# GpSimd instead of VectorE scales the exponentials by the inverse row sums

## What was changed

The multiply of `probabilities` leaves VectorE's list and goes into GpSimd's. VectorE keeps the sum and the inverse (`row_sums`); both are written to one of two buffers, and the sum waits for the multiply of two pairs earlier. In GpSimd's turn the four multiplies stand between the root, the residual copy and the four `combine` steps, whose order relative to the residual copy changes: `combine(d, 0)` now comes ahead of it.

```diff
-        rowmax, rowsum, rowinv = sb("rowmax", [128, HEADS]), sb("rowsum", [128, HEADS]), sb("rowinv", [128, HEADS])
+        rowmax = sb("rowmax", [128, HEADS])
+        rowsum = [sb(f"rowsum{n}", [128, HEADS]) for n in range(2)]
+        rowinv = [sb(f"rowinv{n}", [128, HEADS]) for n in range(2)]
...
-            def probabilities(i, p):
+            def row_sums(i, p):
                 n = i * PAIRS + p
                 b = prob[p]
                 dve.wait_ge(exp_done, n + 1)
-                nc.vector.tensor_reduce(rowsum[:, :], b[:, :, 0:N], AX.X, ALU.add).then_inc(sum_done, 1)
+                if not (isinstance(i, int) and i == 0 and p < 2):
+                    dve.wait_ge(probs_done, n - 1)
+                nc.vector.tensor_reduce(rowsum[p % 2][:, :], b[:, :, 0:N], AX.X, ALU.add).then_inc(sum_done, 1)
                 dve.wait_ge(sum_done, n + 1)
-                nc.vector.reciprocal(rowinv[:, :], rowsum[:, :]).then_inc(inv_done, 1)
-                dve.wait_ge(inv_done, n + 1)
-                nc.vector.tensor_tensor(b[:, :, 0:N], b[:, :, 0:N],
-                                        rowinv.rearrange("p (h o) -> p h o", o=1).broadcast_to([128, HEADS, N]),
-                                        ALU.mult).then_inc(probs_done, 1)
+                nc.vector.reciprocal(rowinv[p % 2][:, :], rowsum[p % 2][:, :]).then_inc(inv_done, 1)
...
@@ VectorE's turn: probabilities(d + 2, p) becomes row_sums(d + 2, p) at the same four places
...
+            def probabilities(i, p):
+                n = i * PAIRS + p
+                b = prob[p]
+                pool.wait_ge(inv_done, n + 1)
+                nc.gpsimd.tensor_tensor(b[:, :, 0:N], b[:, :, 0:N],
+                                        rowinv[p % 2].rearrange("p (h o) -> p h o", o=1).broadcast_to([128, HEADS, N]),
+                                        ALU.mult).then_inc(probs_done, 1)
...
@@ GpSimd's turn
             def turn(d):
+                attended = valid(d + 2)
+                if attended:
+                    probabilities(d + 2, 0)
                 if valid(d + 1):
                     root(mv2, ve2, rs2, 1, mean2, var2, rstd2, d + 1)
                     copied(pool, Uses(d), "y")
+                if attended:
+                    probabilities(d + 2, 1)
+                if valid(d):
+                    combine(d, 0)
                 if valid(d + 2):
                     pool.wait_ge(xr_loaded, (d + 3) * 4 * 16)
                     residual_copy(d + 2)
                 if valid(d):
-                    for e in range(E):
-                        combine(d, e)
+                    combine(d, 1)
+                if attended:
+                    probabilities(d + 2, 2)
+                if valid(d):
+                    combine(d, 2)
+                if attended:
+                    probabilities(d + 2, 3)
+                if valid(d):
+                    combine(d, 3)
                 if valid(d + 4):
                     root(mv1, ve1, rs1, 0, mean1, var1, rstd1, d + 4)
```

More of the change, by code:

```diff
@@ L936, in turn @@
                 if attended:
-                    probabilities(d + 2, 0)
+                    row_sums(d + 2, 0)
                 if up:
@@ L940, in turn @@
                 if attended:
-                    probabilities(d + 2, 1)
+                    row_sums(d + 2, 1)
                 if up:
@@ L951, in turn @@
                 if attended:
-                    probabilities(d + 2, 2)
+                    row_sums(d + 2, 2)
                     outputs_copy(d + 2, 1)
@@ L957, in turn @@
                     logits(d + 2, 3)
-                    probabilities(d + 2, 3)
+                    row_sums(d + 2, 3)
                     outputs_copy(d + 2, 2)
```

## The program it belongs to

```python
# attention, on the layer-normed and rolled x; N = 49 tokens in a window
q, k, v = split(x @ w_qkv.T)
dots = einsum('bhwid,bhwjd->bhwij', q, k) * scale + pos_emb[...] + mask
attn = softmax(dots, axis=-1)
out = einsum('bhwij,bhwjd->bhwid', attn, v) @ w_out.T + b_out
x = x + roll_back(out)
# experts, on the layer-normed tokens t
masked = top-2 of softmax(t @ gate_w + gate_b), renormalised
h = gelu(einsum('bsd,edh->ebsh', t, w1) + b1)
y = einsum('ebsh,ehd->ebsd', h, w2) + b2
t = t + einsum('bse,ebsd->bsd', masked, y)
```

## Baseline

| | |
|---|---|
| median of three runs | 5065.81 us |
| span of the profiled execution | 5062.2 us |
| TensorE matmuls (PE) busy | 4959.3 us, 98% |
| VectorE (DVE) busy | 3722.3 us, 74% |
| ScalarE (ACT) busy | 3005.8 us, 59% |
| GpSimd (POOL) busy | 2047.3 us, 40% |
| chain that ended last | PE 85%, ACT 11%, issue 2%, DVE 1% |

### Its profile

How to read it: one execution, slowest core, us unless ns; L and a number is a source line. 1 busy time by engine, 2 the same in 40 slices (tenths; PEclk the granted TensorE clock), 3 DMA queues, 4 the chain that set the end, 5 groups by cost and what they waited for, 6 DMA issues and landing times.

```text
span 5062.2 us, 143904 instructions
## 1 busy us (share of the span) xinstructions
PE 4959.3 (98%) x52484; PEld 3863.2 (76%) x52484; DVE 3722.3 (74%) x9895; ACT 3005.8 (59%) x6016; POOL 2047.3 (40%) x2444
## 2 busy tenths in 40 slices
PE   6999999999999999999999999999999999999998
PEld 5777777777777777777777777777777777777777
DVE  7777777777777777777777777777777777777775
ACT  3665556655665566556655665566656655566555
POOL 2433443344334433443344334443344334433444
PEclk9999999999999999999999999999999999999999
DMA  1111111111111111111111111111111111111110
GB/s 44 30 26 26 26 30 26 26 26 27 29 26 26 25 31 25 27 25 31 25 27 26 31 25 26 26 30 26 26 26 30 26 26 26 29 27 26 26 27 16
DMA packets 233620, 137.59 MB, mean 27 GB/s; under 512 B 183595, under 2 KB 233499, under 8 KB 233596
## 3 DMA queue, kind: packets, MB, share of 16 engines
q1 hardware_dynamic: 230744, 135.68, 11.3%
q10 hardware_dynamic: 2852, 1.58, 0.1%
HBM read 40.80 MB, written 19.27 MB: 12 GB/s over the span
## 4 chain that ended last, share of the span: by engine, by line
PE 85%; ACT 11%; issue 2%; DVE 1%; DMA 0%; POOL 0%; SPq 0%; POOLq 0%; DVEq 0%
PE mm L477 24%; PE mm L378 19%; PE ps_s L415 16%; ACT vd L614 8%; PE mm L442 8%; PE mm L426 7%; PE mm L451 6%; PE mm L385 3%; ACT hT L670 3%; PE mm L400 2%; DMA kd<-k 0%; SPq L304 0%; DVE prob L766 0%; DVE rowmax L773 0%; DVE prob L775 0%
## 5 line engine op out<-in xcount | busy, mean ns | idle before, releaser
L477 PE MATMUL mm<-w2s,hT 128*112 128x96 f32 x12288 | 1298.3, 263 | 2.8 <-ACT yb L614 2.7
L477 PEld LDWEIGHTS mm<-w2s,hT 128*112 128x112 f32 x12288 | 1258.2, 178 | 48.1 <-issue 39.5
L670 ACT ACTIVATE hT<-mm,drop 128x392 f32<-128x392 f32 x1536 | 824.5, 587 | 286.3 <-PE mm L378 275.3
L980 POOL TENSOR_TENSOR ve<-mv,eps 112x4 f32<-112x4 f32 x256 | 51.7, 202 | 2111.8 <-DVE mv L745 2111.7
L766 DVE SCALAR_TENSOR_TENSOR prob<-ps_s,score_scale,bias 128x392 f32<-128x392 f32 (+1 forms) x1024 | 488.1, 518 | 473.1 <-PE ps_s L415 466.1
L415 PE MATMUL ps_s<-kd,q 128*64 128x196 f32 x6144 | 821.4, 337 | 11.1 <-DVE prob L766 2.2
L991 POOL TENSOR_TENSOR biased<-yb,b2s 112x384 f32<-112x384 f32 x512 | 509.5, 995 | 782.5 <-ACT yb L614 782.5
L614 ACT ACTIVATE probT<-mm 128x392 f32<-128x392 f32 (+1 forms) x1024 | 369.3, 413 | 644.4 <-PE mm L426 644.4
L614 ACT ACTIVATE yb<-mm 112x384 f32<-112x384 f32 x512 | 251.3, 491 | 819.8 <-PE mm L477 819.8
L415 PEld LDWEIGHTS ps_s<-kd,q 128*64 128x64 f32 x6144 | 575.7, 135 | 185.5 <-issue 98.3
L378 PE MATMUL mm<-tT_high,w_high 97*128 97x392 f16 x1536 | 516.6, 336 | 43.7 <-ACT vd L614 42.0
(11 more groups left out here) (124 smaller groups left out, 8405.8 us busy)
## 6 DMA issues: line engine op xcount, KB each, us to landing
kd<-k SPq DMA_DIRECT2D x512, 147.0 KB, 2.9
x_in<-in_x SPq DMA_DIRECT2D x384, 42.0 KB
xr<-in_x SPq DMA_DIRECT2D x384, 42.0 KB
out<-acc SPq DMA_DIRECT2D x384, 42.0 KB
x_in<-in_x SPq DMA_DIRECT2D x128, 21.0 KB
xr<-in_x SPq DMA_DIRECT2D x128, 21.0 KB
out<-acc SPq DMA_DIRECT2D x128, 21.0 KB
w1s<-in_w ACTq DMA_DIRECT2D x1, 576.0 KB
```

Of the source, the lines that this page charges most:

```text
L477: ins = nc.tensor.matmul(ps_h[0:TP, t * C:(t + 1) * C], hT[:, e * EC + j, t * TP:(t + 1) * TP], w2s[:, e * EC + j, :], start=(j == 0), sto ...
L670: done(u, f"up{n}", nc.scalar.activation(hT[:, n, 0:T], ps[:, 0:T], ACT.Gelu, scale=drop[:, 1:2]))
```

## Expected

TensorE, busy for 98% of the span, was taken to bound the kernel. A release 0.55 us late plus about 0.1 us of slower normalising made 0.65 us x 128 strips = 83 us, so 5149 us, range 5100 to 5205 us.

## On the chip

Slower: a run takes 0.56% more time than it did.

The changed kernel took 5093.54 us (median of four runs, 5090.34 to 5096.57) against 5064.07 us for the kernel before, measured beside it: a ratio of 1.0056, 95% interval 1.0042 to 1.0071. It is slower by 29.5 us. The prediction said slower, but 5149 us with a range from 5100 us to 5205 us, so the size was wrong.

What follows compares the result with a forecast made beforehand.

Steps and rivals of the forecast that it cites:

- The wait for the last multiply: Last pair of a strip: its multiply on GpSimd would end near 3568.75 and release TensorE 0.55 us late.
- The step that failed first: GpSimd multiply over 588 elements, scaled from 0.94 us for a 384-element gate multiply: estimated at 1.44 us.
- the hand-over from VectorE: Between VectorE's inverse and GpSimd's multiply in the last pair's chain: 0.05 us to hand over.
- The step that failed second: After the last pair's delay: no later TensorE idle time gives it back, so 0.65 us counts in each of 128 strips.
- The third term: Ahead of the gate product: slower normalising beside a fuller GpSimd could add about 0.1 us.
- A smaller step: Second and third pairs queue behind GpSimd work, close to their transposes; a wait at the third is contained in the fourth's.

## Afterwards

### Why the direction was right and the size wrong

The prediction said: TensorE bounds the kernel, so VectorE's relief brings nothing; the last pair's multiply, at the end of a chain that runs back to back from TensorE's gate product, becomes longer by more than TensorE's slack (the time by which a result could come later without TensorE waiting) and delays it in every turn (a turn of the loop works off one strip and took 39.05 us); 0.65 us a turn over 128 turns, 83 us. The time is 29.5 us above that of before.

**The wait for the last multiply came as forecast.** The main cause of the slowdown is the last of the four multiplies of a strip. On GpSimd it takes 1.18 us where VectorE took 0.77 us, it reaches its end 0.46 us later after its inverse, and TensorE had about 0.13 us to spare (the multiply ended 0.19 us before the transposes began, and 0.06 us pass between the two even where TensorE waits for it); it now starts these transposes about 0.3 us late in every turn. With this one multiply put back on VectorE and the other three left on GpSimd the kernel took 5064.6 us, as long as the kernel before (5068.7 us beside it). With it left on GpSimd but cut to half its heads, 0.68 us long, it took 5062.7 us (5067.1 us beside it). With it alone on GpSimd the loss was all there and more (5107.2 us; in its loop the multiply started 0.09 us later after the inverse, about 12 us in all, behind waiting code that only this test has).

**The step that failed first: the length of the multiply, "0.94 x 588/384 = 1.44 us".** It measured 1.18 us, 0.26 us less, 33 us over 128 turns. Against it, the hand-over from VectorE took 0.08 us and not the 0.05 us assumed. Two faults went into the length. The mean of the kernel's gate multiply, 941 ns, contained executions of up to 1.25 us beside VectorE work; the undisturbed ones took 0.83 us, as the timeline of the kernel before showed. And a fixed part was scaled with the elements: a 4-element GpSimd addition takes 0.20 us. From 0.83 and 0.20 us one gets 0.20 + 0.63 x 588/384 = 1.16 us, and the halved multiply confirms that there is such a part: 0.68 us for half, 1.18 us for the whole, so 0.18 us are fixed. The Trainium skill, in GPSIMD Engine Reference, section "Engine selection", puts GpSimd at about twice VectorE's time for two-input elementwise work. For this multiply, whose second input is one number to each 49 elements, the trace has 1.53 times (1.183 over 0.773 us), and the measurement decides.

**The step that failed second: "TensorE has no idle time later in the turn that gives this back".** It had 0.14 us on average, 17 us over the kernel. Before the change TensorE stood in front of the next strip's first scores until the copy of the keys had landed. A TensorE that arrives 0.34 us later finds them there and is only 0.2 us late afterwards. With two thirds of that copy left out the kernel before took 4866.2 instead of 4881.1 us over 125 turns, and the kernel after gained nothing (4909.0 against 4906.8 us). The wait had been missed because the profile names a releaser for only 0.6 us of it, while two lines of the timeline show it: 0.43 us from matmul to matmul, in one turn, where other such places have 0.26. The larger wait that the profile does name, 42 us for ScalarE's copies of the values, gave nothing back: it stayed at 41.9 us. ScalarE copies there what TensorE has just made, so that its work moved with TensorE's.

**The third term: about 0.1 us lost ahead of the gate product through slower normalising.** It did not come, and 0.04 us were gained instead. The normalising before the second norm's transposes takes 2.4 times as long beside a busy GpSimd as the other norm does (794 against 325 ns), but did so before the change too. Groups of VectorE in the kernel before:

```profile
L750 DVE TENSOR_SCALAR that<-x,mv,rs 112x96 f32<-112x96 f32 x512 | 376.7, 794 | 1.4 <-POOL rs L982 1.4
...
L750 DVE TENSOR_SCALAR xhat<-x_in,mv,rs 112x96 f32<-112x96 f32 x512 | 134.1, 325 | 6.2 <-POOL rs L982 6.2
```

and in the kernel after:

```profile
L752 DVE TENSOR_SCALAR that<-x,mv,rs 112x96 f32<-112x96 f32 x512 | 399.7, 840 | 73.1 <-POOL rs L982 73.1
...
L752 DVE TENSOR_SCALAR xhat<-x_in,mv,rs 112x96 f32<-112x96 f32 x512 | 133.5, 324 | 6.7 <-POOL rs L982 6.7
```

It became 6% longer and starts earlier, since VectorE comes free earlier; the step behind it gained 0.04 us. How long one of these instructions takes goes with the GpSimd operation beside it: in the kernel before 381 of the 512 took more than 0.5 us, and each of them ended 0.06 to 0.07 us behind the end of a GpSimd operation. The term was not without ground: with the last multiply alone on GpSimd, the last of these instructions fell beside a GpSimd addition in 17 turns, took 1.15 instead of 0.32 us, and made those turns 0.24 us longer. The Trainium skill (GPSIMD Engine Reference, section "Key points") states that GpSimd shares its SBUF interfaces with VectorE, with contention for VectorE instructions in a two-port performance mode or with two SBUF inputs. The trace does not tell the mode of these one-input instructions, but it agrees that the two engines hold each other up: 325 ns in a stretch with little GpSimd work against 794 ns beside it.

**A smaller step: the second and third pairs' multiplies were said to queue behind other GpSimd work and to come close to their transposes.** They queued (0.50 and 0.16 us behind the inverse) but did not come close: they ended 2.1 and 0.9 us before the transposes.

Put together, in us a turn: 0.33 late at the last pair by its chain (0.46 less 0.13), 0.05 more lost between the start of its transposes and the product, where the transposes follow a wait of TensorE's (0.87 instead of 0.82 us for the six), less 0.04 gained ahead, less 0.14 the keys give back: 0.20, against 0.21 measured (39.25 less 39.05 us, or 25.7 us over 125 turns). The rest of the loss, 7 us of the two profiled spans, lies in the first and last turns.

Half of that, 3.4 us, lies at the end, and most of this half is TensorE's clock. In the last turn of the kernel after, the wait for the last pair's multiply is 1.05 us instead of 0.59. Stretches of the kernel after (from:to, length, busy time of PE, PEld, DVE, ACT, POOL, granted clock, DMA share, GB/s):

```profile
5040.00:5045.00 5.00, 3.14 (x42) 2.45 (x41) 1.33 (x5) 2.50 (x4) 3.96 (x4) 0.95 0.00 0
5045.00:5050.00 5.00, 5.00 (x16) 2.17 (x15) 2.45 (x14) 2.74 (x5) 0.63 (x2) 0.50 0.12 32
5050.00:5055.00 5.00, 5.00 (x33) 3.34 (x32) 0.00 (x0) 3.85 (x8) 0.00 (x0) 0.87 0.00 0
```

and of the same place in the kernel before:

```profile
5010.00:5015.00 5.00, 3.60 (x50) 3.14 (x49) 2.14 (x4) 2.64 (x5) 2.44 (x3) 1.00 0.00 0
5015.00:5020.00 5.00, 4.82 (x29) 2.58 (x30) 2.85 (x15) 4.43 (x10) 1.02 (x3) 1.00 0.12 30
```

In the kernel after the granted clock fell to 0.50, the lower level of 1.2 GHz, and the matmuls of the up projection took 0.53 instead of 0.33 us until it rose again; before the change it stayed at 1.00. It would be wrong to say that the longer wait brings the clock down. In the kernel after with a third of the keys TensorE waited as long in the same place (0.81, 1.05 and 0.81 us, and it was busy for the same 3.14 of 5 us), and the clock stayed at 1.00:

```profile
5040.00:5045.00 5.00, 3.14 (x33) 2.74 (x32) 1.35 (x4) 2.12 (x5) 2.97 (x3) 1.00 0.01 3
5045.00:5050.00 5.00, 4.82 (x48) 2.82 (x47) 2.85 (x15) 4.43 (x8) 1.63 (x3) 1.00 0.11 30
```

The same held with the last multiply alone on GpSimd. These traces part the two: behind the 125 turns the kernel before took 72.7 us, the kernel with the longer wait and the clock at 1.00 took 73.2 us, and the kernel after, whose clock fell, 76.1 us. So the wait costs about 0.5 us there and the clock about 2.9 us, in the execution that was profiled; what decides whether it falls stays open. The 3.4 us ahead of the 125 turns are not explained: the granted clock is at 0.50 for part of that stretch in every trace, and not for the same part.

### What to carry to other kernels

In this case moving work to an idle engine cost nothing only where the consumer's slack exceeded the added length plus hand-over, and this must be asked at each place of use: three of four uses had that slack and the fourth, at the end of a chain that starts from the bounding engine itself, did not. Take the length of an operation on another engine from undisturbed executions and split off its fixed part before scaling. And before writing that a delay passes through in full, look along the bounding engine's own timeline for gaps larger than usual between instructions, with or without a named releaser: here a wait for something that did not move with the engine, a transfer issued earlier, took a delay up, while a wait for work that hangs on the engine did not.

### What the runs showed of the hardware

- A GpSimd multiply in float32 whose second input is one value to each 49 elements took 0.68 us for 128x294 and 1.18 us for 128x588, that is 0.18 us fixed and 1.70 ns an element; VectorE took 0.773 us for 128x588. On GpSimd a 112x384 multiply by one value to each 96 elements took 0.83 us, and an addition of that size 1.00 us, both of two full tensors and with a second input that repeats 96 different values. Whether the single value or the multiply makes the difference was not tried.
- The hand-over from VectorE's inverse to the multiply was 0.03 us within VectorE and 0.08 us to GpSimd. With a second wait in GpSimd's list, on a count long reached, it was 0.16 us in the loop, where a register instruction of that wait came between, and 0.08 us in the two strips ahead of the loop; on VectorE the same second wait changed nothing (0.03 us).
- A VectorE normalising instruction of 112x96 took 0.32 us with no GpSimd operation beside it. Beside one it took up to 1.19 us, and all 381 longer than 0.5 us in the kernel before ended 0.06 to 0.07 us behind the end of a GpSimd operation.
- The granted clock fell to 0.50 in one trace and stayed at 1.00 in two others, with the same waits of TensorE (0.81, 1.05 and 0.81 us) in the same stretch.
- The copy of the keys took 2.9 us from issue to landing with 147 KB and 1.9 us with a third of that.
